# Expert tiles between the last steps of an attention block: a plan for 44 of 70 tiles, and a second plan for the rest

## The chip, the cores and the metric

The kernel runs on one core of a Trainium2 chip. The metric is device time in microseconds (us) of one execution; a smaller one is better. Before the change the median of three runs is 575.94 us (573.38 to 578.72).

## The reference

The input is `x`, 32 batches of 256 rows of 128 features. All arithmetic is in float32.

```python
def reference(x, ...):
    h = tok(x)                           # windows of 5 rows: h[t] = sum_k x[t+k] @ W[k] + b; 252 tokens a batch
    h = h + attn(layernorm(h))           # attn: norm, 8 heads of 16, causal softmax, output projection, its own residual
    h = h + ffn(layernorm(h))
    return h

def ffn(xt):                             # 32 * 252 = 8064 tokens, 8 experts
    probs = softmax(xt @ Wr + br)        # the router
    G, idx = max(probs), argmax(probs)
    eo = relu(xt @ W1[idx] + b1[idx]) @ W2[idx] + b2[idx]
    return G * eo
```

## The kernel before, in words

**The steps.** The first part goes over the 32 batches in 39 steps (`NB + LAST`). In step i each engine works on several batches at once, each at another stage: the tokeniser for batch i+1, the projections for batch i, the scores and their row maxima (`scores`, `row_max`) for batch i-2, the transposed scores, their exponentials and the causal mask (`scores_T` L1111, `exp_scores` L577, `keep_causal` L485) for i-4, heads, output projection and second norm for i-5, router logits and one-hot for i-6, ranks, positions and the scatter for i-7. A step is written as eight turns, one for each head (`hd`), and each engine's queue runs in the order in which it is written. From step 34 on no scores are left, from step 36 on no exponentials either, and the last step has only the ranks and the scatter of batch 31.

**Bins.** The router gives each token an expert. `ranks` and `positions` (DVE, L908) work out the slot of each token in its expert's bin, `own_position` (L913) moves `next_slot`, and GpSimd scatters the records (normed token, residual, gate, token number) of a batch to HBM by two indirect DMAs (`scatter`, L535). `norm_factor2` (GpSimd, L519 to L524) gives the factor of the second norm, and `normalise2` on ScalarE, a transpose, `logits` and the one-hot on VectorE (L888) follow it. What follows for the next batch comes one step later.

**The plan.** When all 32 batches have positions, VectorE writes the ends of the bins (`tail_i`, L973), then works out by a chain of small operations (L974 to L988) for each of 70 tiles its row in the bins and its expert (`row_i`, `expert_i`). `passed` and `skipped` have 70 x 8 elements. SyncE and ScalarE write a block of empty records behind each bin (`fill_tails`, L339 to L341, four DMAs each). The biases b_1 are transposed by TensorE and copied (L990).

**The tiles.** A tile is 128 records of one expert. `pipeline_b` runs 70 of them on five engines, each in its own order. SyncE loads a tile (L431, ring of 16). TensorE transposes it (L1281), multiplies with W1 (L1288, the hidden matmul) and W2 (L1294, the y matmul). ScalarE copies the transpose (`tT`, L709) and applies relu (`hidT`, L714). VectorE copies the expert's 385 columns (`expert`, L998), adds b_2 (`y_part`, L1003) and applies gate and residual (`y`, L1012). GpSimd writes 128 rows of the output by an indirect DMA (L562, ring of 8). Every fourth tile VectorE and SyncE load four numbers of the plan into registers (`load_values`, L309). The transpose, the hidden result and y each have two PSUM banks. In one turn TensorE takes the transpose of tile t, the hidden matmul of t-1 and the y matmul of t-2:

```python
def step_b(t):                                       # TensorE, before
    tp(ps[:, 0 + t.r % 2, 0:128], tile_in[:, t.r % RING, 0:D], ident[:])
    b = t.lag(1); mm(ps[:, 2 + c, 0:128], expert[:, b.r % 4, 0:D], tT[:, c, :])
    b = t.lag(2); mm(ps[:, 6 + c, 0:D], hidT[:, c, :], expert[:, b.r % 4, D:2 * D])
```

VectorE adds b_2 for tile t-3 and writes y for t-4 in the turn in which it copies the expert of tile t.

## Time and profile before

| | |
|---|---|
| median of three runs | 575.94 us (573.38 to 578.72) |
| the profiled execution | 572.63 us |
| its span, first to last instruction | 570.9 us |
| mean granted clock of TensorE | 0.934 |
| busy: TensorE, VectorE, ScalarE, GpSimd | 84%, 74%, 61%, 68% |

The profile is one execution. Times inside it are microseconds from the start of its span, and durations are compared with the span, not with the median. PE is TensorE (PEld its weight loads), DVE VectorE, ACT ScalarE, POOL GpSimd, SP SyncE; a q behind a name is that engine's queue of register, DMA and branch instructions. A float32 matmul shows as two records. The granted clock is a share of 2.4 GHz: 1.00 is that level and 0.50 is 1.2 GHz.

### The profile page before, as it was taken

Reading aid. Unit: us, or ns where it says so; the run is one execution under the profiler, and the core shown is the slowest. Engines: PE = TensorE matmul, PEld = TensorE weight load, DVE = VectorE, ACT = ScalarE, POOL = GpSimd, SP = SyncE. Lnnn points to the kernel's source line nnn. Section 1 sums busy time; section 2 is a strip of 40 time slices with the busy share of each in tenths; the row PEclk is TensorE's granted clock in tenths of the full one; section 3 lists DMA queues with packets and bytes.
Section 4 is the critical chain, followed back from the end, with each engine's and each line's share of the span. In section 5 each row is a group of like instructions: output and inputs, shape, how many; then the busy total and the mean of one; then the engine's idle time right before and its main releaser. Section 6 shows DMA issues by size and latency. Waiting matters only on the chain.

```text
span 570.9 us, 17437 instructions
## 1 busy us (share of the span) xinstructions
PE 478.3 (84%) x4393; PEld 391.9 (69%) x4393; DVE 423.8 (74%) x1587; ACT 348.6 (61%) x910; POOL 386.4 (68%) x767
## 2 busy tenths in 40 slices
PE   6668999999999999999999999999888427777650
PEld 5547788777888887778888877788765216556540
DVE  6356778888888888888888888888884536666650
ACT  1344677777777777777777777777765216554430
POOL 6231566777777877777777776777877416777774
PEclk9897999999999999999999999999998659987875
DMA  3253455454444444344444443433411146555530
GB/s 83 58 144 93 126 156 149 132 160 113 124 120 128 132 138 124 110 119 122 117 120 135 136 122 116 119 110 112 145 51 39 38 142 174 162 153 156 143 91 15
DMA packets 67456, 67.44 MB, mean 118 GB/s; under 512 B 35139, under 2 KB 58447, under 8 KB 67410
## 3 DMA queue, kind: packets, MB, share of 16 engines
q1 hardware_dynamic: 60498, 53.92, 33.5%
q0 software_dynamic: 6336, 12.47, 6.9%
q10 hardware_dynamic: 576, 0.53, 0.3%
q8 instruction: 19, 0.31, 0.2%
q14 instruction: 27, 0.22, 0.1%
HBM read 40.46 MB, written 26.48 MB: 117 GB/s over the span
## 4 chain that ended last, share of the span: by engine, by line
PE 50%; DVE 13%; issue 12%; ACT 9%; DMA 6%; POOL 3%; DVEq 3%; SPq 2%; ACTq 1%; POOLq 0%
PE ps L1054 13%; PE ps L1073 5%; PE ps L1080 4%; PE ps L1111 3%; DMA out_dram<-y,tile_in 3%; PE ps L1099 3%; PE ps L1097 3%; ACT P L577 3%; DVE rest L798 2%; DVEq L309 2%; PE ps L1148 2%; PE ps L1124 2%; PE ps L1095 2%; PE ps L1163 2%; POOL out_dram L562 2%
## 5 line engine op out<-in xcount | busy, mean ns | idle before, releaser
L485 POOL TENSOR_SCALAR_AFFINE_SELECT P<-P 126x252 f32<-126x252 f32 x256 | 103.9, 418 | 79.8 <-ACT P L577 66.3
L577 ACT ACTIVATE P<-ps 126x378 f32<-126x378 f32 x256 | 122.9, 483 | 48.0 <-PE ps L1113 47.8
L765 DVE TENSOR_REDUCE nmax<-ps 126x3 f32<-126x378 f32 x256 | 137.1, 546 | 15.5 <-PE ps L1099 12.6
L562 POOL DMA_INDIRECT out_dram<-y,tile_in x70 | 69.5, 992 | 35.4 <-DVE y L1012 18.6
L1054 PE MATMUL ps<-tok_w_sb,xT 128*126 128x128 f32 x640 | 86.0, 285 | 2.3 <-DMA tok_b_sb<-in_L_tok_b_dram 1.7
L1054 PEld LDWEIGHTS ps<-tok_w_sb,xT 128*126 128x126 f32 x640 | 80.4, 200 | 3.3 <-DMA tok_b_sb<-in_L_tok_b_dram 2.1
L535 POOL DMA_INDIRECT bins<-rec,slot x64 | 67.3, 1051 | 21.7 <-issue 11.2
L1111 PE MATMUL ps<-Q,K 99*126 99x252 bf16 x256 | 74.5, 292 | 4.8 <-ACT P L577 2.7
L1099 PE MATMUL ps<-causal,ident_bf 126*126 126x252 bf16 x256 | 70.5, 275 | 0.0
L1097 PE MATMUL ps<-K,Q 96*126 96x252 bf16 x256 | 70.3, 275 | 0.0
L1095 PE MATMUL ps<-K,Q 96*126 96x126 bf16 x256 | 59.0, 230 | 5.2 <-DVE nmax L765 3.3
L1288 PE MATMUL ps<-tT,expert 128*128 128x128 f32 x140 | 37.4, 354 | 22.5 <-DVE expert L998 22.4
L1113 PE MATMUL ps<-Q,K 99*126 99x126 bf16 x256 | 55.8, 218 | 0.0
L1111 PEld LDWEIGHTS ps<-Q,K 99*126 99x126 bf16 x256 | 34.7, 136 | 21.7 <-ACT P L577 11.2
L714 ACT ACTIVATE hidT<-ps,expert 128x128 f32<-128x128 f32 x70 | 25.8, 368 | 34.2 <-PE ps L1288 31.0
L1288 PEld LDWEIGHTS ps<-tT,expert 128*128 128x128 f32 x140 | 25.4, 226 | 30.8 <-DVE expert L998 26.7
L998 DVE COPY expert<-experts 128x385 f32 x70 | 25.7, 371 | 26.4 <-issue 26.4
L1124 PE MATMUL ps<-P,V 126*32 126x252 f32 x512 | 41.2, 394 | 2.0 <-POOL P L485 2.0
L1095 PEld LDWEIGHTS ps<-K,Q 96*126 96x126 bf16 x256 | 34.8, 136 | 8.8 <-DVE nmax L765 5.4
L1113 PEld LDWEIGHTS ps<-Q,K 99*126 99x126 bf16 x256 | 35.3, 138 | 2.1
L597 ACT ACTIVATE qk<-ps,qk_bias 128x252 f32<-128x252 f32 x64 | 26.6, 467 | 15.8 <-PE ps L1073 15.8
L1097 PEld LDWEIGHTS ps<-K,Q 96*126 96x126 bf16 x256 | 35.4, 138 | 0.2
(164 smaller groups left out, 1227.4 us busy)
## 6 DMA issues: line engine op xcount, KB each, us to landing
splits<-parts SPq DMA_DIRECT2D x96, 126.0 KB, 2.3
Q<-splits SPq DMA_DIRECT2D x96, 126.0 KB
K<-splits SPq DMA_DIRECT2D x96, 126.0 KB
tile_in<-bins SPq DMA_DIRECT2D x70, 129.0 KB, 2.3
xt<-in_x_dram SPq DMA_DIRECT2D x32, 128.0 KB, 2.8
out_dram<-y,tile_in POOLq DMA_INDIRECT x70, 2.3
experts<-in_L_ffn_W_dram SPq DMA_DIRECT2D x2, 512.0 KB
bins<-rec,slot POOLq DMA_INDIRECT x64
```

The lines of the kernel that those rows point to most:

```text
L485: g.affine_select(out=diag, in_=diag, compare_op=ALU.is_ge, fill=0.0, base=0, pattern=[[0, 2], [1, HALF]], channel_multiplier=-1).then_inc ...
L535: g.indirect_dma_start(bins, bass.IndirectOffsetOnAxis(ap=slot[0:HALF, c, n:n + 1], axis=0), rec[0:HALF, c, n, :], None, bounds_check=E * ...
L562: g.indirect_dma_start(out.rearrange("b t u -> (b t) u"), bass.IndirectOffsetOnAxis(ap=tile_in[:, t.r % RING, IDCOL:REC].bitcast(I32), axi ...
L577: a.activation(P[0:HALF, hd, :], ps[0:HALF, TRN + hd % 2, 0:TRI], ACT.Exp).then_inc(exp_sb, 1)
L765: v.tensor_reduce(nmax[0:HALF, b.r % 2, :, 0, hd], ps[0:HALF, NAT + hd % 2, 0:TRI].rearrange("p (c s) -> p c s", c=3), AX.X, ALU.max, nega ...
L1054: last = mm(ps[0:HALF, M1, n * D:(n + 1) * D], xT[:, b.r % 2, n * HALF + k:(n + 1) * HALF + k], tok_w_sb[:, k, :], start=(k == 0), stop=(k ...
L1095: mm(ps[0:HALF, bank, 0:HALF], Q[0:ROWS, c, hd, 0:HALF], K[0:ROWS, c, hd, 0:HALF], start=True, stop=False, skip_group_check=True)
L1097: mm(ps[0:HALF, bank, HALF:TRI], Q[0:ROWS, c, hd, HALF:T], K[0:ROWS, c, hd, :], start=False, stop=False, skip_group_check=True)
L1099: mm(bass_diag(ps[0:HALF, bank, 0:TRI]), ident_bf[0:HALF, 0:HALF], causal[0:HALF], start=False, stop=True, skip_group_check=True).then_inc ...
L1111: mm(ps[0:HALF, bank, 0:T], K[0:MROWS, c, hd, 0:HALF], Q[0:MROWS, c, hd, :], start=True, stop=True, skip_group_check=True)
L1113: mm(ps[0:HALF, bank, T:TRI], K[0:MROWS, c, hd, HALF:T], Q[0:MROWS, c, hd, HALF:T], start=False, stop=True, skip_group_check=True).then_in ...
L1288: mm(ps[:, 2 + c, 0:128], expert[:, b.r % 4, 0:D], tT[:, c, :], start=True, stop=True).then_inc(hid_ps, 1)
```

## The change

Once 26 batches have positions, at least 44 of the 70 tiles are full whatever the rest of the tokens does (`SURE`). In step 33 VectorE makes a plan for those 44 (L970 to L993 of the new file), between the turns of heads 1 and 2; SyncE then loads tiles 0 to 7, and 8 to 15 in step 34. Tiles run in steps 34 to 38: two a step in 34 and 35 (`NARROW`, transpose and hidden result share one bank), four a step in 36 to 38, so 16 tiles (`STEP_TILES`). The other 54 follow after the steps as written-out code without loops. After step 38 VectorE writes `tail_i` and makes the second plan for tiles 44 to 69. SyncE issues the loads of tiles 16 to 19 ahead of its pads, and those of 20 to 43 behind them; only those from 44 on wait for the second plan, all scatters and all pads. ScalarE's four pads stand between tiles 19 and 20. The transpose and y have one bank each now, the hidden result two, and TensorE's turn is y(t-2), hidden(t-1), transpose(t). GpSimd's output DMAs of tiles 0 to 12 stand in steps 35 to 38.

```diff
+    PLAN_STEP = NB + 1
+    TILE_STEP, WIDE_STEP = PLAN_STEP + 1, PLAN_STEP + 3
+    NARROW = 2 * (WIDE_STEP - TILE_STEP)
+    STEP_TILES = NARROW + 4 * (NB + LAST - WIDE_STEP)
+    KNOWN = PLAN_STEP - LAST
+    SURE = (KNOWN * T - E * 127 + 127) // 128
...
+        TILE_T, TILE_H, TILE_Y = NAT + 1, TRN, M1
...
+                if isinstance(i.k, int) and i.n == PLAN_STEP:
+                    sp.wait_ge(s_rows, 1)
+                    for n in range(4):
+                        sp.wait_ge(scattered[n], 16 * 2 * len(range(n, KNOWN, 4)))
+                    load_tiles(0, RING // 2)
+                if isinstance(i.k, int) and i.n == TILE_STEP:
+                    load_tiles(RING // 2, STEP_TILES)
...
+            load_tiles(STEP_TILES, STEP_TILES + GROUP)
             fill_tails(sp, 0)
+            load_tiles(STEP_TILES + GROUP, SURE)
+            sp.wait_ge(s_rows, 2)
...
+                    if isinstance(i.k, int) and i.n >= WIDE_STEP - 1 and hd % 2:
+                        t = step_tile(i.n, hd) - 3
+                        if t >= 0:
+                            tile_out(t)
...
+            for t in range(STEP_TILES, TILES + 1):
+                if t == STEP_TILES + GROUP:
+                    fill_tails(act, 1)
+                tile_turn(t)
...
+            def plan(first, count):
+                rows, places = slice(first, first + count), slice(0, count)
+                round_up = 127.0 if first else 0.0
+                link(v.scalar_tensor_tensor(count_i[:], next_slot[0:1], round_up - 127.0, bin_start[0:1], ALU.add, ALU.subtract))
...
+            def finish(t):
+                tile_done(dve, y_ps, t)
+                tile_done(dve, y_sb, t - 2)
+                v.tensor_tensor(y_part[:, t % 2, :], ps[:, TILE_Y, 0:D], expert[:, t % 4, 2 * D:3 * D], ALU.add).then_inc(y_half, 1)
+                tile_done(dve, y_half, t)
+                slot_done(dve, y_out, t - Y_RING)
+                v.scalar_tensor_tensor(y[:, t % Y_RING, :], y_part[:, t % 2, :], tile_in[:, t % RING, GATE:GATE + 1],
+                                       tile_in[:, t % RING, D:2 * D], ALU.mult, ALU.add).then_inc(y_sb, 1)
...
+            def tile_step(n, hd):
+                if n == PLAN_STEP and hd == 1:
+                    dve.wait_ge(slots_moved, KNOWN)
+                    plan(0, SURE)
+                    first_bias()
...
+            def tile_y(t):
+                tile_done(pe, hid_sb, t)
...
+                tile_done(pe, y_half, t - 1)
+                mm(ps[:, TILE_Y, 0:D], hidT[:, t % 2, :], expert[:, t % 4, D:2 * D], start=True, stop=True).then_inc(y_ps, 1)
+
+            def tile_turn(t):
+
+                if t - 2 >= NARROW:
+                    tile_y(t - 2)
+                if NARROW <= t - 1 < TILES:
+                    tile_hid(t - 1)
+                if t < TILES:
+                    tile_T(t)
```

The order of instructions on an engine shows three places. First TensorE over the last tiles, before; L1281 is the transpose, L1288 the hidden matmul, L1294 the y matmul.

```order
L1281 MATMUL ps<-ident,tile_in 128x128 [waits tT_sb,t_in4]
L1288 MATMUL ps<-tT,expert 128x128 [waits hid_sb,tT_sb,expert_sb]
L1294 MATMUL ps<-expert,hidT 128x128 [waits y_half,hid_sb]
L1281 MATMUL ps<-ident,tile_in 128x128 [waits tT_sb,t_in5]
L1288 MATMUL ps<-tT,expert 128x128 [waits hid_sb,tT_sb,expert_sb]
```

The same place after, where L1306 is the transpose, L1325 the y matmul and L1316 the hidden one:

```order
L1306 MATMUL ps<-ident,tile_in 128x128 [waits tT_sb,t_in4]
L1325 MATMUL ps<-expert,hidT 128x128 [waits y_half,hid_sb]
L1316 MATMUL ps<-tT,expert 128x128 [waits hid_sb,tT_sb,expert_sb]
L1306 MATMUL ps<-ident,tile_in 128x128 [waits tT_sb,t_in5]
L1325 MATMUL ps<-expert,hidT 128x128 [waits y_half,hid_sb]
```

The y matmul moved from the end of a turn to its start, so it comes right behind the transpose.

Second VectorE from the one-hot of batch 31 (step 37, head 7) to its positions (step 38, head 2), before:

```order
L883 TENSOR_REDUCE first<-hit 126x2
L888 TENSOR_TENSOR onehot<-hit,first 126x16
L897 TENSOR_REDUCE lsum<-lexp 126x2
L901 RECIPROCAL rec<-lsum 126x2
L908 TENSOR_TENSOR pos<-ps,next_slot 126x16
L913 TENSOR_TENSOR next_slot<-ps,next_slot 126x8
```

and after, with `y_part` and `y` of tiles 9 and 10, and a register load and the expert of tile 12:

```order
L921 TENSOR_TENSOR onehot<-hit,first 126x16
L1016 TENSOR_TENSOR y_part<-ps,expert 128x128
L1019 SCALAR_TENSOR_TENSOR y<-y_part,tile_in 128x128
L930 TENSOR_REDUCE lsum<-lexp 126x2
L934 RECIPROCAL rec<-lsum 126x2
L321 TENSOR_LOAD expert_i
L321 ISA x8
L1010 ISA
L1010 COPY expert<-experts 128x385
L1016 TENSOR_TENSOR y_part<-ps,expert 128x128
L1019 SCALAR_TENSOR_TENSOR y<-y_part,tile_in 128x128
L941 TENSOR_TENSOR pos<-ps,next_slot 126x16
```

Two instructions became nine, plus a register load, between the one-hot and the positions.

Third GpSimd between the factor of batch 30 (step 35) and that of batch 31 (step 36), before:

```order
L519 TENSOR_SCALAR neg_m<-mv 126x2 [waits mv2_sb,z3_sb]
L520 TENSOR_SCALAR var_e<-mv 126x2
L522 TENSOR_TENSOR rstd<-var_e,neg_half 126x2 [waits pool_var2]
L524 TENSOR_TENSOR neg_mz<-neg_m,rstd 126x2 [waits pool_rstd2]
L535 DMA bins<-rec,slot 65664x258 [waits z3_sb,id_sb,slot_sb,gate_sb]
L535 DMA bins<-rec,slot 65664x258
L519 TENSOR_SCALAR neg_m<-mv 126x2 [waits mv2_sb,z3_sb]
```

and after, where L553 is the output DMA and L545 the scatter:

```order
L534 TENSOR_TENSOR neg_mz<-neg_m,rstd 126x2 [waits pool_rstd2]
L553 DMA out_dram<-y,tile_in 8064x128 [waits y_sb] x2
L545 DMA bins<-rec,slot 65664x258 [waits z3_sb,id_sb,slot_sb,gate_sb]
L553 DMA out_dram<-y,tile_in 8064x128 [waits y_sb]
L545 DMA bins<-rec,slot 65664x258
L553 DMA out_dram<-y,tile_in 8064x128 [waits y_sb]
L529 TENSOR_SCALAR neg_m<-mv 126x2 [waits mv2_sb,z3_sb]
```

Four output DMAs came between the two factors, beside the two scatters.

## Rows read from the trace of the kernel before

**Rows 1.** Windows: stretch, busy us (count) PE, PEld, DVE, ACT, POOL, clock, DMA, GB/s

```profile
448.20:455.70 7.50, 3.08 (x15) 2.39 (x15) 3.04 (x22) 1.46 (x4) 3.42 (x6) 0.50 0.12 35
...
470.50:497.00 26.50, 21.08 (x131) 16.79 (x130) 18.32 (x72) 16.25 (x52) 17.95 (x18) 0.98 0.62 176
497.00:555.50 58.50, 38.88 (x211) 33.21 (x210) 35.69 (x133) 25.98 (x84) 44.71 (x46) 0.81 0.49 136
```

**Rows 2.** Timeline of VectorE, the plan: start us, us, what [idle <-releaser]

```profile
455.73 0.15 DVE L973 CAST tail_i<-next_slot 1x8 int32<-1x8 f32 x1
455.80 0.15 DVE L974 TENSOR_TENSOR count_i<-next_slot,bin_start 1x8 int32<-1x8 f32 x1
...
456.64 0.72 DVE L980 TENSOR_TENSOR passed<-tiles_end,tile_no 1x560 f32<-1x560 f32 x1
...
460.15 0.15 DVE L990 COPY experts<-ps 128x8 f32<-128x8 f32 x1
```

**Rows 3.** GpSimd's output DMAs: one-line view (min/median/max ns), then the last in the timeline

```profile
L562 POOL DMA_INDIRECT out_dram<-y,tile_in x70: 966/972/1167, 473.9 to 563.4; - x70
...
563.38 0.97 POOL L562 DMA_INDIRECT out_dram<-y,tile_in  x1 [0.30 <-issue]
```

**Rows 4.** Timeline of VectorE, tiles: the first y_part, a register load, the last y

```profile
470.51 0.29 DVE L1003 TENSOR_TENSOR y_part<-ps,expert 128x128 f32<-128x128 f32 x1 [6.28 <-PE ps L1294]
...
474.81 0.35 DVE L1012 SCALAR_TENSOR_TENSOR y<-y_part,tile_in 128x128 f32<-128x128 f32 x1
476.21 0.36 DVE L998 COPY expert<-experts 128x385 f32 x1 [1.06 <-issue]
476.49 0.28 DVE L1003 TENSOR_TENSOR y_part<-ps,expert 128x128 f32<-128x128 f32 x1
...
555.50 0.35 DVE L1012 SCALAR_TENSOR_TENSOR y<-y_part,tile_in 128x128 f32<-128x128 f32 x1 [0.18 <-DMA out_dram<-y,tile_in]
```

**Rows 5.** Timeline of VectorE and TensorE in steps 33 and 34

```profile
418.67 0.55 DVE L765 TENSOR_REDUCE nmax<-ps 126x3 f32<-126x378 f32 x1 [0.50 <-PE ps L1099]
...
425.82 0.17 DVE L901 RECIPROCAL rec<-lsum 126x2 f32<-126x2 f32 x1
...
426.51 0.30 PE L1111 MATMUL ps<-Q,K 99*126 99x252 bf16 x1
```

**Rows 6.** Timeline of tiles: TensorE at the low clock, then one turn at full clock

```profile
468.45 0.77 PE L1288 MATMUL ps<-tT,expert 128*128 128x128 f32 x2
...
469.25 0.63 PE L1288 MATMUL ps<-tT,expert 128*128 128x128 f32 x2
...
469.68 0.79 PE L1294 MATMUL ps<-expert,hidT 128*128 128x128 f32 x2
...
476.63 0.49 PE L1288 MATMUL ps<-tT,expert 128*128 128x128 f32 x2 [0.71 <-DVE expert L998]
...
476.96 0.42 PE L1294 MATMUL ps<-expert,hidT 128*128 128x128 f32 x2
...
477.16 0.37 ACT L714 ACTIVATE hidT<-ps,expert 128x128 f32<-128x128 f32 x1 [0.94 <-PE ps L1288]
477.22 0.27 PE L1281 MATMUL ps<-ident,tile_in 128*128 128x128 f32 x1
...
477.52 0.27 ACT L709 COPY tT<-ps 128x128 f32<-128x128 f32 x1
```

**Rows 7.** Timeline: GpSimd's factors of batches 30 and 31, VectorE before `tail_i`

```profile
442.81 0.23 POOL L524 TENSOR_TENSOR neg_mz<-neg_m,rstd 126x2 f32<-126x2 f32 x1
...
448.33 0.19 POOL L519 TENSOR_SCALAR neg_m<-mv 126x2 f32<-126x2 f32 x1 [1.58 <-DVE mv L856]
...
454.10 0.18 DVE L888 TENSOR_TENSOR onehot<-hit,first 126x16 bf16<-126x16 f32 x1
...
454.95 0.17 DVE L908 TENSOR_TENSOR pos<-ps,next_slot 126x16 f32<-126x16 f32 x1 [0.40 <-PE ps L1198]
```

**Rows 8.** Timeline of ScalarE's queue: the four pads

```profile
456.81 3.84 ACTq L341 DMA_DIRECT2D bins<-blank  x4
```

More of the change, by code:

```diff
@@ L218, in build @@
         pool_rstd2 = sem("pool_rstd2")
-        s_plan = sem("s_plan")
+        s_rows, s_experts = sem("s_rows"), sem("s_experts")
         s_tail = sem("s_tail")
@@ L310, in load_values, with tile_done, slot_done, step_tile @@
                                                             min_val=0, max_val=max_val)[1]
-        def pipeline_b(eng, step, upto, lag=0, table=None, max_val=0):
-            start = RING
-            loops = (TILES - start) // RING
-            rest = start + loops * RING
-            def steps(k, first, at, count):
-                values = []
-                for j in range(count):
-                    t = Row(k, first + j - lag, RING)
-                    if table is not None and j % GROUP == 0 and (first + j < TILES or not isinstance(k, int)):
-                        values += load_values(eng, table, at + j, min(GROUP, TILES - first - j) if isinstance(k, int) else GROUP,
-                                              max_val)
-                    if t.live(TILES + upto):
-                        step(t, *values[j:j + 1])
-            steps(0, 0, 0, start)
-            with eng.Fori(0, loops) as k:
-                steps(k, start, k * RING + start, RING)
-            steps(0, rest, rest, TILES + upto - rest)
+        def tile_done(eng, s, t):
+            if t >= 0:
+                eng.wait_ge(s, t + 1)
+        def slot_done(eng, ring, t):
+            if t >= 0:
+                eng.wait_ge(ring[t % len(ring)], 16 * (t // len(ring) + 1))
+        def step_tile(n, hd):
+            return NARROW + 4 * (n - WIDE_STEP) + hd // 2
         def fill_tails(eng, first):
@@ L455, in _ @@
             g.memset(one_e[:], 1.0)
+            g.memset(capped[:], 0.0)
+            g.memset(done[:], 0.0)
             link(g.memset(before[:], 1.0))
@@ new lines, in first_bias, with copy_expert @@
+            def first_bias():
+                dve.wait_ge(b1T_ps, 1)
+                v.tensor_copy(experts[:, :, 3 * D], ps[:, TILE_Y, 0:E]).then_inc(b1T_sb, 1)
+                dve.wait_ge(b1T_sb, 1)
+            tile_experts = {}
+            def copy_expert(t):
+                if t % GROUP == 0:
+                    dve.wait_ge(s_experts, 1 if t < SURE else 2)
+                    for m, e in enumerate(load_values(dve, expert_i, t, min(GROUP, TILES - t), E - 1)):
+                        tile_experts[m] = e
+                tile_done(dve, y_half, t - 4)
+                v.tensor_copy(expert[:, t % 4, :],
+                              experts[:, bass.ds(tile_experts[t % GROUP], 1), :].rearrange("p a c -> p (a c)")).then_inc(expert_sb, 1)
@@ L991, in _ @@
-            dve.wait_ge(s_plan, 2)
-            dve.wait_ge(b1T_sb, 1)
-            def step_b(t, e=None):
-                if t.live(TILES):
-                    wait(dve, y_half, t.lag(4), rows=TILES)
-                    v.tensor_copy(expert[:, t.r % 4, :], experts[:, bass.ds(e, 1), :].rearrange("p a c -> p (a c)")).then_inc(expert_sb, 1)
-                b = t.lag(3)
-                if b.live(TILES):
-                    wait(dve, y_ps, b, rows=TILES)
-                    wait(dve, y_sb, b.lag(2), rows=TILES)
-                    v.tensor_tensor(y_part[:, b.r % 2, :], ps[:, 6 + b.r % 2, 0:D],
-                                    expert[:, b.r % 4, 2 * D:3 * D], ALU.add).then_inc(y_half, 1)
-                b = t.lag(4)
-                if b.live(TILES):
-                    wait(dve, y_half, b, rows=TILES)
-                    u = b.lag(Y_RING)
-                    if not (isinstance(u.k, int) and u.n < 0):
-                        wait_dma(dve, y_out, u, rows=TILES)
-                    v.scalar_tensor_tensor(y[:, b.r % Y_RING, :], y_part[:, b.r % 2, :], tile_in[:, b.r % RING, GATE:GATE + 1],
-                                           tile_in[:, b.r % RING, D:2 * D], ALU.mult, ALU.add).then_inc(y_sb, 1)
@@ L1015, in _ @@
-            pipeline_b(dve, step_b, upto=4, table=expert_i, max_val=E - 1)
+            plan(SURE, TILES - SURE)
+            for t in range(STEP_TILES, TILES + 2):
+                tile_turn(t)
         @block.tensor
```

229 lines of the change are left out of this document (152 added, 77 removed).

## The prediction

> **What bounds the kernel now.** I read the windows first, then the timeline of the last 120 us engine by engine, then the one-tile view of the output DMA. Up to step 33 the four compute engines work together. After that there are three stretches. Steps 34 to 38 (426 to 455.7 us) are a drain: fewer and fewer batches are live, and by its last 7.5 us TensorE's granted clock is 0.50, the 1.2 GHz level [rows 1]. Then nothing but the plan runs: VectorE writes `tail_i` at 455.73, is done with the plan at 460.30 [rows 2], and the pads, the register loads and the first load of a tile follow, so that the first y_part starts at 470.5. Last come 70 expert tiles. There GpSimd sets the pace: one output DMA is 0.97 us, the middle of 70 cases, and 0.30 us of issue stand ahead of each, 1.27 together [rows 3]. VectorE is through at 555.85 [rows 4], GpSimd at 564.35, and the last 6.55 us to 570.9 are the landing of the last rows and the end of the program. So 70 tiles cost 70 x 1.27 = 89 us on GpSimd, behind a gap of some 15 us in which no engine has a tile.
>
> **What goes.** The gap (VectorE's `tail_i` at 455.73 to the first y_part at 470.5), and 13 of 70 output DMAs, which now stand inside the steps. What is late next is either GpSimd (57 DMAs at 1.27 us) or the chain of one tile through the engines, which the change makes tighter. I work out where `tail_i` lands, then the tiles behind it.
>
> **The first plan, in step 33.** The old plan with its copy of b_1 takes from 455.80 to 460.30, 4.5 us [rows 2]. Four of its ops run over 560 elements; one is 0.72 long (456.64), some 0.76 with the link to the next, while the small ones before it take (456.64 - 455.80)/5 = 0.17 each. Over 352 elements I put the four at 0.55 (in proportion between 0.17 and 0.76), so 0.84 less; three small ops are new, 0.5 more: 4.2 us. They stand behind the second row_max, where VectorE idled 0.50 us before the third [rows 5] and not again in that step. TensorE needs those maxima two heads later, so the rest shows: **+3.7 us**. Bounds: 1.5 (if TensorE's lead hides two heads) and 4.7.
>
> **Steps 34 and 35, two tiles each.** VectorE is free for the tiles at 425.99 and TensorE comes to the first hidden matmul when it would now start L1111 at 426.51 [rows 5]; both move by the 3.7. VectorE needs a register load (1.06 us idle) and the start of the copy to its end, 0.28 to 0.36 [rows 4], so TensorE waits about 1.0 us. Four hidden matmuls add 0.27 to 0.3 each to TensorE's queue (one follows another op at 0.26 to 0.33 [rows 6]), two pairs of y and transpose at the end of a step 0.55 each, and one relu of 0.37 stands ahead of an exp: 1.0 + 1.2 + 1.1 + 0.4 = **+3.7 us**. The other transposes and copies fall into waits that are there now. Bounds 0 and 7.
>
> **Steps 36 and 37, four tiles each.** On GpSimd the factor for batch 31 (448.33) now stands behind four output DMAs and two scatters; its predecessor ended at 443.04 [rows 7]. 6 x 1.27 = 7.6 us from 443.04 gives 450.7 against 448.33: **+2.3 us** over the 7.4 above. In step 37 the relu and copy of a tile (0.37 + 0.27) and one copy of expert weights (0.27) stand in the chain from the transpose of batch 31 to its one-hot; 0.2 comes back if the clock is up: **+0.7**. The bounds are -1 (the clock at 2.4 GHz where it was at 0.50) and 5.
>
> The Trainium skill, "SBUF — State Buffer", section "SBUF: two separate sides", speaks against just this spot: DMAs that GpSimd issues are held up while VectorE runs an fp32 copy from SBUF to SBUF. The rows show the 70 output DMAs at 0.966 / 0.972 / 1.167 us with a copy of expert weights beside nearly each [rows 3]. By the rule four of them would be 0.36 longer, 1.4 us more in all; by the row nothing, and I go by the row.
>
> **Step 38.** Between the one-hot (454.10) and the positions (454.95) of batch 31 VectorE spends 0.85 us [rows 7]. Now it also does two finishes of a tile, a register load and a copy: 2 x 0.6 + 1.06 + 0.3 = 2.6, of which 0.3 falls into the wait that is there: **+2.3**. After the positions stand three more finishes at the pace of the tile chain (1.22, below), 3.6 us where 0.78 were: **+2.8**. Bounds for both 3 and 7. So `tail_i` comes at 455.73 + 3.7 + 3.7 + 2.3 + 0.7 + 2.3 + 2.8 = **471.2 us**.
>
> **The second plan.** From `tail_i` to its end 4.57 us now [rows 2]; four ops over 208 elements at 0.40 instead of 0.76, less 1.4; two small ops more, 0.35; no copy of b_1, less 0.15: 3.4. Then a register load and the copy up to the next y_part, 1.06 + 0.28 [rows 4]: y_part of tile 14 at **476.0**.
>
> **The rate of a tile afterwards.** This is the term that decides. Before, TensorE's turn is transpose(t), hidden(t-1), y(t-2) with two banks each, so a result has a turn to get ready. Now it is y(t-2), hidden(t-1), transpose(t). At the full clock hidden to relu is 0.53 (476.63, 477.16), relu 0.37, the copy behind it 0.27, to the next hidden 0.05: 1.22 us around the loop; y after relu and then hidden is as long (0.53 + 0.37 + 0.05 + 0.27) [rows 6]. Each fourth turn VectorE loads registers: y_part to y_part is 0.33 + 1.40 + 0.28 = 2.01 (474.81 to 476.21 to 476.49 [rows 4]), and y(t-1) waits for it until 2.01 + 0.33 = 2.34 where the loop would be there at 1.98: 0.36. A group is 4 x 1.22 + 0.36 = 5.24, **1.31 us a tile**, just above GpSimd's 1.27, which is the floor. At the 1.2 GHz level the hidden matmul is 0.77 long (468.45) where it was 0.49, so hidden to relu is 0.80, and one pair follows another at 0.43 (469.25, 469.68) [rows 6]: 0.80 + 0.37 + 0.05 + 0.43 = 1.65. 55 intervals from tile 14 to 69 are 72.1 us at 1.31. I take 9 us at the low clock (behind the plan and behind the pads): 9/1.65 x 0.34 = 1.9. ScalarE's four pad DMAs, 3.84 us [rows 8], and a first register load of about 0.9 now stand in the middle of the tiles, where some 0.95 of slack exists (0.59 in the loop, 0.36 of the load): 3.8. Together **77.8 us**, last y_part at 553.8.
>
> **The end.** y_part 0.33, y 0.35, GpSimd 0.05 + 0.97, then the same 6.55: 562.0 us. That is 8.9 under the span of 570.9. The profiled execution took 572.63, so 563.7; the median of the runs is 575.94, 1.0058 times that execution, so I forecast **567 us**, 1.5% less.
>
> **Rivals.**
> (a) TensorE's clock stays at the low level through the tiles. For it: 0.81 granted in 497 to 555.5 us, where TensorE stops for each register load, and 0.50 wherever the engine is idle [rows 1]; the new loop leaves TensorE short waits in every tile. Against it: 0.98 in 470.5 to 497, with the same register loads. All 55 intervals at 1.65 give 90.8 instead of 74.0: 578.8, or 584 us as a median, **slower** by 1.4%. It decides from (570.9 - 562.0 + 74.0)/55 = 1.51 us a tile upwards. The Trainium skill, "TensorE: Matmul & The Clock Gate", section "A second HAM failure mode: psum-queue depth-cycling", has this rule: small idles between groups of matmuls, from cycling through PSUM banks, make the clock swing between its levels.
> (b) The steps hide nothing: each of 16 turns costs its 1.22, with 3.7 for the plan and 4.2 for four register loads, 27.4 us instead of 15.5. Then the span is 573.9, the median 579 us, **no change**. For it: all queues are in order and the tile's ops wait for each other across three engines, in the midst of a chain that waits as well. Against it: VectorE is busy for 3.0 and ScalarE for 1.5 of the 7.5 us from 448.2 to 455.7 [rows 1].
> (c) The steps hide all but the first plan and step 38, 8.8 us instead of 15.5: span 555.3, median 560 us. For it the same row; against it GpSimd's six DMAs in a row.
> (d) The change doesn't do much of what its words say: of 44 tiles that are known early only 16 stand in steps. That is in the order already and in my sum.
>
> **How the numbers follow.** My forecast 0.48, (a) 0.17, (b) 0.20, (c) 0.15. The forecast's own range is 561 to 573 (the bounds above, mostly not all at one end). To hold 8 in 10 the range goes to 557 below, most of (c), and to 582 above, all of (b) and the milder half of (a). A measurement tells about 1% from no change, 570.2 and 581.7. Faster: 0.15 of (c) and 0.40 of mine, 0.55; slower: most of (a) and 0.06 of (b), 0.20; within 1%: 0.25.
>
> **What would show it.** Right: `tail_i` within 2 us of 471, tile copies of expert weights from step 34 on, y_part every 1.22 us with a longer one each fourth, GpSimd waiting for VectorE's y and no longer "issue", the last output DMA 1 us behind the last y. Wrong: a granted clock near 0.5 over the tiles (a), `tail_i` beyond 478 (b) or before 467 (c), an idle of more than 4.5 us for the second plan, or tiles that wait for their loads behind SyncE's pads.

## The result, and the profile after

The changed kernel takes **584.29 us** (median of four, 582.76 to 591.54), against 574.66 us for the kernel before on the same chip (571.20 to 578.72): **1.6% slower**, ratio 1.016, 95% interval 1.008 to 1.023. I had forecast 567. The profiled execution is the longest of the four, 591.54 us, span 589.8, because its start-up was long: up to step 33 the code is the same, and it was 6 us later there than in the profile of before. So I measure every kernel here from one row that all of them have, the positions of batch 24 on VectorE, to the end of the span. That is 589.8 - 404.29 = 185.5 us after the change, and 570.9 - 398.15 = 172.75 before: **+12.8 us** between the two profiles, where the medians differ by 9.6. Some executions are longer than the others of their kernel, at a lower clock: the ratios in this document leave them out, the medians are over all, and the profiles of the changed kernel, filler_half and combo_plan34 are of such executions.

The row of batch 24 in VectorE's timeline before (start, duration, engine, line, operation, tiles and shapes, idle before it and what ended it); that of batch 31 stood in [rows 7]:

```profile
398.15 0.16 DVE L908 TENSOR_TENSOR pos<-ps,next_slot 126x16 f32<-126x16 f32 x1
```

And the rows of batches 24 and 31 in the same view after:

```profile
404.29 0.17 DVE L941 TENSOR_TENSOR pos<-ps,next_slot 126x16 f32<-126x16 f32 x1
...
474.23 0.17 DVE L941 TENSOR_TENSOR pos<-ps,next_slot 126x16 f32<-126x16 f32 x1
```

The steps now end 17 us later behind that row (`tail_i` 74.5 us behind it, 57.6 before), which is what the gap and 16 tiles were to be bought with. The second plan, from VectorE's timeline after; its parts stood in [rows 2] and its register load in [rows 4]:

```profile
478.83 0.15 DVE L1102 CAST tail_i<-next_slot 1x8 int32<-1x8 f32 x1
...
480.70 0.36 DVE L982 TENSOR_TENSOR skipped<-passed,skip 1x208 f32<-1x208 f32 x1
...
482.23 0.17 DVE L988 TENSOR_SCALAR expert_i<-expert_f 1x26 int32<-1x26 f32 x1
483.87 0.36 DVE L1010 COPY expert<-experts 128x385 f32 x1 [1.47 <-issue]
484.14 0.28 DVE L1016 TENSOR_TENSOR y_part<-ps,expert 128x128 f32<-128x128 f32 x1
```

The gap of 14.8 us from `tail_i` to the next y_part has become 5.3. The gain is there; it is lost behind it. The windows after (columns as in [rows 1], the granted clock is the third number from the right):

```profile
456.00:466.00 10.00, 5.87 (x43) 5.24 (x43) 7.42 (x39) 3.77 (x13) 7.66 (x10) 0.91 0.34 93
466.00:476.00 10.00, 7.46 (x33) 6.27 (x32) 6.33 (x31) 3.95 (x14) 7.43 (x8) 0.50 0.22 65
476.00:486.00 10.00, 5.43 (x20) 3.85 (x20) 6.67 (x28) 1.76 (x7) 7.08 (x7) 0.50 0.38 120
486.00:496.00 10.00, 5.59 (x20) 4.14 (x20) 3.54 (x13) 1.92 (x9) 5.05 (x5) 0.50 0.74 203
496.00:581.00 85.00, 70.81 (x247) 51.13 (x246) 46.42 (x148) 25.93 (x99) 47.91 (x50) 0.50 0.35 99
```

From 466 us to the end TensorE is granted 1.2 GHz and nothing else, where [rows 1] had 0.98 and 0.81. It is not an idle engine: 70.8 of 85 us are busy. What a tile looks like there, in the timeline:

```profile
504.90 0.80 PE L1325 MATMUL ps<-expert,hidT 128*128 128x128 f32 x2 [0.24 <-ACT hidT L680]
...
505.49 0.64 PE L1316 MATMUL ps<-tT,expert 128*128 128x128 f32 x2
...
505.92 0.42 PE L1306 MATMUL ps<-ident,tile_in 128*128 128x128 f32 x1
...
506.16 0.37 ACT L680 ACTIVATE hidT<-ps,expert 128x128 f32<-128x128 f32 x1 [1.16 <-PE ps L1316]
506.43 0.26 ACT L675 COPY tT<-ps 128x128 f32<-128x128 f32 x1
...
506.58 0.80 PE L1325 MATMUL ps<-expert,hidT 128*128 128x128 f32 x2 [0.24 <-ACT hidT L680]
```

One y matmul follows another at 506.58 - 504.90 = 1.68 us. Relu stands between the hidden matmul and the y matmul of its tile, and only a transpose is there to cover it: ScalarE sits idle for 1.16 us until the hidden result is there, TensorE for 0.24 until relu is. Each fourth tile takes 1.79 (VectorE's register load), a group of four 6.83. The same groups in part 5 of the page (busy, mean ns | idle before, and on what):

```profile
L553 POOL DMA_INDIRECT out_dram<-y,tile_in x70 | 68.9, 984 | 48.6 <-issue 30.0
L1325 PE MATMUL ps<-expert,hidT 128*128 128x128 f32 x140 | 52.7, 478 | 28.2 <-ACT hidT L680 14.9
L680 ACT ACTIVATE hidT<-ps,expert 128x128 f32<-128x128 f32 x70 | 25.6, 366 | 80.6 <-PE ps L1316 70.1
L1016 DVE TENSOR_TENSOR y_part<-ps,expert 128x128 f32<-128x128 f32 x70 | 20.2, 289 | 30.9 <-PE ps L1325 30.7
```

GpSimd's output DMAs are as long as in [rows 3], but they come every 1.68 us with the tiles and not every 1.27: at this rate it is the tile chain that they wait for.

### The profile page after: what moved, and what is told of

It reads as the page before. It is cut to its first block, busy times and chain, and to the rows that moved or that the text cites. A ratio compares the mean times of both kernels' runs of the same rounds, so it can differ in the third digit from the quotient of the medians.

```text
span 589.8 us, 17156 instructions
## 1 busy us (share of the span) xinstructions
PE 515.0 (87%) x4393; PEld 416.1 (71%) x4393; DVE 435.2 (74%) x1603; ACT 340.8 (58%) x910; POOL 387.6 (66%) x769
## 4 chain that ended last, share of the span: by engine, by line
PE 54%; DVE 13%; issue 11%; ACT 9%; DMA 4%; DVEq 3%; SPq 2%; POOL 2%; ACTq 1%; POOLq 0%
PE ps L1144 11%; PE ps L1325 6%; PE ps L1163 5%; PE ps L1170 3%; PE ps L1201 3%; PE ps L1189 3%; PE ps L1187 3%; PE ps L1316 3%; DVEq L321 2%; PE ps L1185 2%; DVE nmax L798 2%; ACT P L592 2%; PE ps L1253 2%; PE ps L1214 2%; PE ps L1238 2%
## 5 line engine op out<-in xcount | busy, mean ns | idle before, releaser
L553 POOL DMA_INDIRECT out_dram<-y,tile_in x70 | 68.9, 984 | 48.6 <-issue 30.0
L1144 PE MATMUL ps<-tok_w_sb,xT 128*126 128x128 f32 x640 | 87.7, 289 | 1.9 <-DMA tok_b_sb<-in_L_tok_b_dram 1.3
L1144 PEld LDWEIGHTS ps<-tok_w_sb,xT 128*126 128x126 f32 x640 | 82.4, 205 | 2.7 <-DMA tok_b_sb<-in_L_tok_b_dram 1.7
L545 POOL DMA_INDIRECT bins<-rec,slot x64 | 66.8, 1044 | 21.2 <-issue 11.2
L1201 PE MATMUL ps<-Q,K 99*126 99x252 bf16 x256 | 74.9, 292 | 4.3 <-ACT P L592 2.5
L1325 PE MATMUL ps<-expert,hidT 128*128 128x128 f32 x140 | 52.7, 478 | 28.2 <-ACT hidT L680 14.9
L1187 PE MATMUL ps<-K,Q 96*126 96x252 bf16 x256 | 71.9, 281 | 0.0
L1325 PEld LDWEIGHTS ps<-expert,hidT 128*128 128x128 f32 x140 | 33.8, 300 | 52.3 <-ACT hidT L680 44.3
L1201 PEld LDWEIGHTS ps<-Q,K 99*126 99x126 bf16 x256 | 35.1, 137 | 20.5 <-ACT P L592 10.2
L1185 PEld LDWEIGHTS ps<-K,Q 96*126 96x126 bf16 x256 | 35.5, 139 | 14.0 <-DVE nmax L798 4.8
L1316 PE MATMUL ps<-tT,expert 128*128 128x128 f32 x140 | 42.7, 407 | 2.1 <-DVE expert L1010 2.1
L1010 DVE COPY expert<-experts 128x385 f32 x70 | 26.4, 380 | 23.7 <-issue 23.7
L1016 DVE TENSOR_TENSOR y_part<-ps,expert 128x128 f32<-128x128 f32 x70 | 20.2, 289 | 30.9 <-PE ps L1325 30.7
L1316 PEld LDWEIGHTS ps<-tT,expert 128*128 128x128 f32 x140 | 36.3, 317 | 2.3 <-DVE expert L1010 2.3
```

The lines of the kernel that those rows point to most:

```text
L545: g.indirect_dma_start(bins, bass.IndirectOffsetOnAxis(ap=slot[0:HALF, c, n:n + 1], axis=0), rec[0:HALF, c, n, :], None, bounds_check=E * ...
L553: g.indirect_dma_start(out.rearrange("b t u -> (b t) u"), bass.IndirectOffsetOnAxis(ap=tile_in[:, t % RING, IDCOL:REC].bitcast(I32), axis= ...
L1144: last = mm(ps[0:HALF, M1, n * D:(n + 1) * D], xT[:, b.r % 2, n * HALF + k:(n + 1) * HALF + k], tok_w_sb[:, k, :], start=(k == 0), stop=(k ...
L1185: mm(ps[0:HALF, bank, 0:HALF], Q[0:ROWS, c, hd, 0:HALF], K[0:ROWS, c, hd, 0:HALF], start=True, stop=False, skip_group_check=True)
L1187: mm(ps[0:HALF, bank, HALF:TRI], Q[0:ROWS, c, hd, HALF:T], K[0:ROWS, c, hd, :], start=False, stop=False, skip_group_check=True)
L1201: mm(ps[0:HALF, bank, 0:T], K[0:MROWS, c, hd, 0:HALF], Q[0:MROWS, c, hd, :], start=True, stop=True, skip_group_check=True)
```

## The experiments

Two questions. What makes a tile 1.7 us long: the turn (theory 1), the single banks (theory 2), or the clock that the tiles start with (theory 3)? And what would the change be worth without that? The column "stretch" is the one above, positions of batch 24 to the end of the span; "tiles" is from the 15th y_part to the last, 55 intervals; both are read from the profile. Ratio and interval are against the kernel before on the same chip, the medians are of 4 to 10 runs of each changed kernel and 4 to 19 of the kernel before.

| kernel | median us | ratio (95%) | stretch | tiles |
|---|---|---|---|---|
| before | 574.66 to 576.61 | | 172.8 | 68.8 |
| changed | 584.29 | 1.016 (1.008 to 1.023) | 185.5 | 96.6 |
| order_back | 571.58 | 0.993 (0.988 to 0.997) | 169.4 | 78.9 |
| filler | 570.98 | 0.995 (0.990 to 0.999) | 169.0 | 79.8 |
| before_y_first | 603.44 | 1.050 (1.043 to 1.056) | 199.1 | 92.7 |
| pads_first | 586.62 | 1.018 (1.011 to 1.026) | 183.2 | 93.3 |
| filler_half | 578.77 | 1.000 (0.995 to 1.005) | 180.1 | 90.7 |
| combo | 563.35 | 0.979 (0.971 to 0.986) | 162.8 | 70.6 |
| combo_plan34 | 564.10 | 0.980 (0.973 to 0.986) | 166.7 | 70.9 |
| combo_no_step | 572.37 | 0.995 (0.991 to 0.998) | 171.5 | 69.7 |
| filler_before | 574.80 | 1.001 (0.997 to 1.004) | 174.7 | 69.2 |
| spread | 560.59 | 0.976 (0.967 to 0.984) | 161.0 | 74.9 |
| spread_plain | 567.09 | 0.985 (0.978 to 0.992) | 166.5 | 81.4 |
| spread_step_filler | 560.58 | 0.976 (0.968 to 0.984) | 160.5 | 75.0 |

**order_back: the turn alone, in the changed kernel.**

```diff
             for t in range(STEP_TILES, TILES + 2):     # TensorE
-                tile_turn(t)
+                if t < TILES:
+                    tile_T(t)
+                if t - 1 < TILES:
+                    tile_hid(t - 1)
+                tile_y(t - 2)
...
-                tile_turn(t)                           # ScalarE
+                if t < TILES:
+                    tile_copy(t)
+                tile_relu(t - 1)
```

> The changed kernel, with only the turn of the tiles behind the steps put back: TensorE takes transpose(t), hidden(t-1), y(t-2) and ScalarE copy(t), relu(t-1); the single banks for the transpose and y stay. In the changed kernel the y_part of tile 14 to that of tile 69 took 96.7 us, 1.76 a tile. Theory 1 (the new turn y, hidden, transpose makes the loop hidden, relu, y, hidden, and TensorE's short waits in it keep the clock at 0.50): a tile then costs what GpSimd needs, 1.28 us, so 55 of them 70 to 76 and the time about 20 us less than the changed kernel, near 564. Theory 2 (the single banks for transpose and y are what holds TensorE): the time stays within 4 us of the changed kernel. Theory 3 (the clock is low for what happened ahead of the tiles, whatever the turn): 1.5 to 1.6 a tile at a clock of 0.50, some 8 us less.

The tiles fell from 96.6 to 78.9 us, the stretch by 16.1 and the median by 12.7; theories 2 and 3 as I had put them are out. Theory 1 got the direction and most of the size (78.9 where I said 70 to 76, 12.7 where I said about 20). One group of tiles (8.33 us) holds ScalarE's pads; the rest of what is missing goes with the clock, which no longer sits at its low level but doesn't stay up either (spread_plain, below, prices that). Four of its windows:

```profile
486.00:496.00 10.00, 5.69 (x26) 5.16 (x26) 4.67 (x16) 3.45 (x12) 5.13 (x6) 0.61 0.87 230
496.00:506.00 10.00, 7.50 (x37) 5.89 (x35) 6.38 (x21) 4.92 (x16) 7.01 (x8) 0.83 0.53 152
...
516.00:526.00 10.00, 7.53 (x34) 6.28 (x34) 6.11 (x20) 4.04 (x13) 5.84 (x6) 0.67 0.56 152
...
536.00:546.00 10.00, 7.12 (x37) 5.41 (x35) 6.54 (x22) 4.87 (x16) 7.56 (x8) 0.89 0.57 151
```

TensorE's timeline shows one rise and one fall. L1327 is the y matmul here, L1318 the hidden one:

```profile
519.34 0.77 PE L1327 MATMUL ps<-expert,hidT 128*128 128x128 f32 x2
...
520.58 0.74 PE L1327 MATMUL ps<-expert,hidT 128*128 128x128 f32 x2
...
521.79 0.46 PE L1327 MATMUL ps<-expert,hidT 128*128 128x128 f32 x2
...
523.73 0.49 PE L1318 MATMUL ps<-tT,expert 128*128 128x128 f32 x2 [1.37 <-DVE expert L1012]
...
525.17 0.64 PE L1327 MATMUL ps<-expert,hidT 128*128 128x128 f32 x2
```

At the low clock a tile takes 520.58 - 519.34 = 1.24 us in this turn, and TensorE has no wait until the next register load; within that stretch its matmuls come back to the full clock (0.46 long, where they were 0.77). Behind the wait of 1.37 us for a register load the clock falls again.

**before_y_first: the turn alone, in the kernel before.** Its two PSUM banks each and its later finish stay.

The diff shows TensorE's part, cut to the matmuls; their waits move with them, and on ScalarE relu(t-1) and copy(t) are swapped in the same way.

```diff
             def step_b(t):
-                    tp(ps[:, 0 + t.r % 2, 0:128], tile_in[:, t.r % RING, 0:D], ident[:]).then_inc(tT_ps, 1)
+                    mm(ps[:, 6 + c, 0:D], hidT[:, c, :], expert[:, b.r % 4, D:2 * D], start=True, stop=True).then_inc(y_ps, 1)
...
                     mm(ps[:, 2 + c, 0:128], expert[:, b.r % 4, 0:D], tT[:, c, :], start=True, stop=True).then_inc(hid_ps, 1)
...
-                    mm(ps[:, 6 + c, 0:D], hidT[:, c, :], expert[:, b.r % 4, D:2 * D], start=True, stop=True).then_inc(y_ps, 1)
+                    tp(ps[:, 0 + t.r % 2, 0:128], tile_in[:, t.r % RING, 0:D], ident[:]).then_inc(tT_ps, 1)
```

> The kernel before with one edit: in the loop over the 70 tiles TensorE takes y(t-2), hidden(t-1), transpose(t), and ScalarE relu(t-1), copy(t). Two banks each, VectorE's lag and everything ahead of the tiles stay. Theory 1 (the turn): the tiles go from 1.3 to 1.65 us and the clock to 0.50, 70 x 0.3 = 20 to 25 us slower than before. Theory 2 (the single banks) or theory 3 (what stands ahead of the tiles): the same as before within 3 us.

28 us slower by the medians, 26 by the stretch. Two banks don't help: a tile of 521.42 - 519.75 = 1.67 us and the same clock as in the changed kernel, in a kernel in which only the order on TensorE and ScalarE was touched. First TensorE and ScalarE in its timeline, then its windows:

```profile
519.75 0.80 PE L1283 MATMUL ps<-expert,hidT 128*128 128x128 f32 x2 [0.24 <-ACT hidT L710]
...
521.01 0.37 ACT L710 ACTIVATE hidT<-ps,expert 128x128 f32<-128x128 f32 x1 [1.16 <-PE ps L1290]
...
521.42 0.80 PE L1283 MATMUL ps<-expert,hidT 128*128 128x128 f32 x2 [0.24 <-ACT hidT L710]
```

```profile
496.00:556.00 60.00, 50.91 (x178) 36.90 (x179) 29.83 (x108) 18.51 (x72) 34.20 (x36) 0.50 0.41 113
```

**filler: the clock alone.** Extra work that no output uses.

```diff
             for t in range(STEP_TILES, TILES + 2):
                 tile_turn(t)
+                for _ in range(4):
+                    mm(ps[0:HALF, MID, 0:HALF], ones_bf[:], before[:], start=True, stop=True)
```

> The changed kernel with extra work that no output uses: four bf16 matmuls of 126 columns into an unused PSUM bank behind each turn of tiles behind the steps. They take away TensorE's waits, not the loop. If the clock is the reason why my rate of 1.31 us a tile was missed, it comes to 1.00 in the tiles and a tile to 1.31 to 1.40: 18 to 22 us less than the changed kernel. If the loop is slow whatever the clock, or if the clock doesn't rise, the tiles stay at 1.7 us or get longer by the four matmuls (0.2 to 0.4 a tile, 10 to 20 us more).

The clock came to 1.00 and the tiles to 79.8 us, 16.8 less, though TensorE does more. The timeline of this kernel, in which L1428 is the fillers, and its windows:

```profile
526.62 0.49 PE L1325 MATMUL ps<-expert,hidT 128*128 128x128 f32 x2
...
526.95 0.39 PE L1316 MATMUL ps<-tT,expert 128*128 128x128 f32 x2
...
527.28 0.39 PE L1428 MATMUL ps<-before,ones_bf 128*126 128x126 bf16 x4
527.38 0.37 ACT L680 ACTIVATE hidT<-ps,expert 128x128 f32<-128x128 f32 x1 [0.65 <-PE ps L1316]
...
527.79 0.49 PE L1325 MATMUL ps<-expert,hidT 128*128 128x128 f32 x2
```

```profile
496.00:556.00 60.00, 45.20 (x392) 39.64 (x392) 40.15 (x129) 22.37 (x86) 43.28 (x44) 1.00 0.41 116
```

A tile takes 527.79 - 526.62 = 1.17 us at the full clock. The turn of a register load takes 1.99, so a group 5.50 instead of 6.83.

**filler_half: is the low clock inherited, or does the turn make it?** The four fillers stand only behind turns 16 to 39 (`range(4 if t < 40 else 0)`).

> The changed kernel (turn y, hidden, transpose) with the four fillers only behind the turns of tiles 16 to 39; from tile 40 on it is the changed kernel again. With fillers all through, the clock was 1.00 from 496 us to the end and a group of four tiles took 5.50 us; without any, 0.50 and 6.83. If the clock of the changed kernel stays at its low level only because it starts the tiles there (the state ahead of them), it stays at 1.00 behind tile 40, at 5.2 to 5.5 a group. If the turn itself lets the clock fall, it is back at 0.50 within a few groups behind tile 40 and a group takes 6.83.

The last filler runs at 518.28. The next tiles still run at the full clock, with 1.20 and 0.35 us of wait ahead of y, then the clock is down and stays down. Its windows, and two of its y matmuls in the timeline:

```profile
516.00:518.00 2.00, 1.76 (x18) 1.49 (x16) 1.75 (x7) 1.05 (x4) 1.26 (x2) 1.00 0.37 101
518.00:520.00 2.00, 1.50 (x14) 1.12 (x12) 0.65 (x2) 0.98 (x4) 1.70 (x2) 1.00 0.69 195
520.00:522.00 2.00, 0.83 (x6) 0.62 (x6) 1.81 (x6) 0.53 (x3) 1.09 (x3) 1.00 0.48 129
522.00:524.00 2.00, 1.76 (x7) 1.35 (x8) 1.30 (x5) 0.59 (x3) 1.70 (x2) 0.53 0.54 174
524.00:526.00 2.00, 1.76 (x8) 1.35 (x8) 0.64 (x2) 0.52 (x2) 1.28 (x3) 0.50 0.21 46
```

```profile
520.82 0.46 PE L1325 MATMUL ps<-expert,hidT 128*128 128x128 f32 x2 [1.20 <-DVE y_part L1016]
...
521.96 0.67 PE L1325 MATMUL ps<-expert,hidT 128*128 128x128 f32 x2 [0.35 <-ACT hidT L680]
```

The groups of four are 5.50 with fillers, then 6.23, then 6.83 to the end. So it is not what stood ahead of the tiles: the turn had the clock here, lost it behind the first register load without fillers, and did not get it back. The fall itself is no mark of this turn, for order_back shows one too (behind 1.37 us of wait); what this turn lacks is the return.

**pads_first: the term for ScalarE's pads.** `if t == STEP_TILES + GROUP:` becomes `if t == STEP_TILES:` ahead of `fill_tails(act, 1)`.

> The changed kernel with ScalarE's four pads ahead of tile 16 instead of between tiles 19 and 20. If they cost what I charged (3.8 us in the middle of the tiles) and are covered by the second plan at the new place, 3 to 4 us less. If the low clock or the loads of tiles are what the tiles wait for there, no difference beyond 1 us.

In the trace the one long group (10.17 us where the others are 6.83) is gone and the tiles take 3.3 us less; the stretch is 2.3 us shorter, as the steps took 0.7 more and the gap behind `tail_i` 0.2. The medians (586.62 and 584.29, four runs each) don't show it: the start-up alone differs by 8 us between the profiles of this study (positions of batch 24 at 396.1 to 404.3). This is why the column "stretch" is there.

**combo: turn, fillers and pads together.**

> The changed kernel with three edits at once: the turn put back (transpose, hidden, y), the four bf16 fillers behind each turn, and ScalarE's pads ahead of tile 16. From the first positions row that VectorE shows behind 395 us (batch 24) to the end of the span, which leaves the start-up out, it took 172.8 us before the change, 185.5 in the changed kernel, 169.4 with the turn put back and 169.0 with fillers alone. If the rate of a tile is now set by GpSimd's 1.27 us (0.97 and 0.30 of issue), a group of four takes 5.1 to 5.2 instead of 5.50 with fillers alone (13 groups: 4 to 5 us less), and the pads give back 3.3: about 161 us, some 564 us as a median. If the chain of a tile sets the rate even at the full clock and with this turn, a group stays at 5.5 and the stretch at 165 to 166.

**2.1% faster than before**, near the 564 us expected (the stretch is 162.8, I had said 161). The tiles take 70.6 us, 1.28 each: GpSimd's rate, with the single banks and the tight finish of the change. So theory 2 is out at the full clock too. Its windows:

```profile
490.00:520.00 30.00, 22.33 (x209) 20.62 (x207) 21.59 (x70) 14.34 (x47) 21.64 (x23) 1.00 0.60 175
520.00:550.00 30.00, 22.92 (x212) 20.89 (x211) 21.55 (x70) 14.42 (x46) 22.55 (x23) 1.00 0.37 105
```

**filler_before: does the kernel before lose anything by its clock?** Fillers behind its turns.

> The kernel before with the four bf16 fillers behind each turn of its 70 tiles, which no output uses. In 497 to 555.5 us its clock was 0.81, and its tiles were still paced by GpSimd at 1.27 us. If GpSimd alone sets the rate there, the clock goes to 1.00 and the time stays within 2 us of before. If the low stretches of the clock cost it something too (groups of four tiles at 4.8 to 5.5 us where GpSimd needs 5.1), 3 to 6 us faster.

No. The clock rose to 0.94 (not 1.00) in 490 to 550 us (0.88 and 0.84 before in the two halves) and the tiles stayed at 69.2 us. Where GpSimd sets the pace, TensorE's clock is free to fall.

**combo_no_step: what are 16 tiles in the steps worth?** `TILE_STEP, WIDE_STEP = NB + LAST, NB + LAST`, both plans at their places.

> The kernel called combo with both plans at their places, but no tile inside the steps: all 70 stand behind them. It prices the tiles in the steps. The steps then end 57.6 + 5.5 = 63 us after the positions of batch 24, instead of 74.5, and 70 tiles at 1.28 instead of 54 stand behind: 11.5 less and 20.5 more, some 9 us slower than combo, near the 172.8 us of before. If tiles in the steps cost nearly what tiles behind them do (1.28 each), within 3 us of combo.

8.7 us slower than combo by the stretch, 9.0 by the medians. (SyncE's first loads behind the steps are of tiles 8 to 11 here.) `tail_i` comes 62.5 us behind batch 24's positions here, 74.6 in combo: the 16 tiles cost 12.1 us in the steps, 0.76 each, and 1.28 each behind them. And 62.5 against 57.6 before is the price of the first plan, 4.9 us.

**combo_plan34: the first plan a step later.** `PLAN_STEP = NB + 2`, `SURE = 44`, so 12 tiles in the steps.

> The kernel called combo with the first plan a step later, in step 34, where no scores are left (27 batches known, still 44 tiles in it), and 12 tiles in the steps instead of 16. The stall of the first plan was 5.5 us in step 33, 3.7 by my sum. If it is the place that makes it cost, most of it goes, and the four tiles that move behind the steps cost their 1.28 each there (5.1) less what they cost in the steps (11.5 us for 16, 0.7 each, 2.9): 4 to 5 less and 2.3 more, 2 to 3 us faster than combo. If the plan stops TensorE for as long in step 34, 2 us slower than combo.

A miss. The positions of batches 26 and 27 stand 11.6 us apart, 7.55 before, so the plan stops the steps for 4.1 us there, just as it does in step 33 (batches 25 and 26 stand 13.96 us apart in combo_no_step, 9.85 before). With four more tiles behind the steps the stretch of its profile is 3.9 us longer than combo's, but the medians, 564.10 and 563.35, don't show a difference.

**spread: the plans drawn out.** Each operation of the plans is put in a list and one is issued behind each piece of VectorE's work; the wait for its predecessor stands ahead of it, not behind it.

```diff
-            def link(ins):
-                chain[0] += 1
-                ins.then_inc(s_plan2, 1)
-                dve.wait_ge(s_plan2, chain[0])
+            def link(make, done=None):
+                def run():
+                    if chain[0]:
+                        dve.wait_ge(s_plan2, chain[0])
+                    if done is None:
+                        chain[0] += 1
+                    make().then_inc(s_plan2 if done is None else done, 1)
+                todo.append(run)
...
                         if b.live():
                             stage(b, *rest_of)
+                            next_op()
```

> The kernel called combo with both plans drawn out over VectorE's queue: of the first plan one operation behind each piece of work of step 33 from the third row_max on, of the second plan one behind each expert copy and each finish of tiles 14 to 21. Work and results are the same. In combo the first plan held up step 33 by 4.9 us (against the kernel before), and from tail_i to the next y_part went 5.65 us. If these are waits that nothing needs so early, the first falls to 1 to 3 us, the second to 1.5 to 2.5: from batch 24's positions to the end 155.5 to 158 instead of 162.75, a median near 558. If GpSimd or the drain sets the pace there anyway, less than 2 us.

Less than half of what was expected: the stretch is 161.0, 1.8 less than combo's, where I had said 155.5 to 158. From batch 24's positions to batch 31's went 67.7 us, 70.0 in combo: 2.3 came from the first plan. The second gave nothing. VectorE has its next y_part 1.86 us behind `tail_i` as expected, but the tiles stop right behind it, as its timeline shows:

```profile
471.32 3.82 ACTq L343 DMA_DIRECT2D bins<-blank  x4
...
475.24 0.27 ACT L675 COPY tT<-ps 128x128 f32<-128x128 f32 x1 [4.64 <-issue]
...
475.65 0.45 PE L1322 MATMUL ps<-ident,tile_in 128*128 128x128 f32 x1 [3.16 <-ACT tT L675]
```

ScalarE's four pads had lain beside the second plan. With the plan gone, they are the gap of the tile chain: the first group behind `tail_i` is 10.13 us, 6.33 in combo. GpSimd, which sets the pace, hardly feels that gap. It still has output DMAs and scatters in its queue, back to back at 0.30 us of issue until 477.8:

```profile
476.84 0.97 POOL L553 DMA_INDIRECT out_dram<-y,tile_in  x1 [0.30 <-issue]
478.56 0.97 POOL L553 DMA_INDIRECT out_dram<-y,tile_in  x1 [0.75 <-issue]
...
483.76 0.97 POOL L553 DMA_INDIRECT out_dram<-y,tile_in  x1 [1.47 <-DVE y L1030]
```

What it idles beyond 0.30 us ahead of its DMAs adds up to 4.2 us from `tail_i` to the end, and to 3.6 in combo.

**spread_plain: spread without fillers**, so with nothing that the reference doesn't need.

> The kernel called spread without the fillers, so that no work is done that the reference does not need: turn put back, pads ahead of tile 16, plans drawn out. The fillers were worth about 3.3 us in combo (162.75 against 169.4 less 3.3 for the pads). If the clock falls behind the tiles' register loads as in order_back, 2 to 5 us slower than spread, near 561. If the shorter gap keeps the clock up, the same as spread.

5.5 us longer than spread by the stretch and 6.5 by the medians, somewhat more than the 2 to 5 expected (81.4 against 74.9 in the tiles), and **1.5% faster than before**. It has the swinging clock of order_back, 0.69 over the tiles in its windows, where spread has 1.00:

```profile
480.00:547.00 67.00, 52.57 (x233) 42.92 (x231) 43.97 (x148) 29.36 (x94) 44.88 (x46) 0.69 0.50 143
```

**spread_step_filler: fillers also in steps 37 and 38**, four at each head.

> The kernel called spread with four fillers also at each head of steps 37 and 38, where combo's clock was 0.50 (460 to 480 us). If the low clock is what makes those steps long, 1 to 3 us less than spread. If they wait for GpSimd's DMAs and VectorE's register loads, the clock rises or not and the time stays within 1 us, or the fillers stand in the way (64 of them, 0.1 each at the full clock) and it is 1 to 3 us slower.

The clock went from 0.50 to 1.00 in 460 to 470 us and the stretch from 161.0 to 160.5. GpSimd is busy for 7.87 of these 10 us (7.74 in spread) and has nothing but its 0.30 us of issue ahead of each DMA: it sets the pace there, not TensorE.

## Why the prediction was wrong

From batch 24's positions to the end I had predicted 172.75 - 8.9 = 163.9 us; it is 185.5. The 21.6 us of error, by the terms of the sum:

- **The steps** (plan 1, steps 34 to 38): +15.5 us predicted, 74.54 - 57.58 = 17.0 measured, 1.5 off. The first plan was 3.7 in my sum and costs 4.9 (combo_no_step). The slack of 0.5 that I had subtracted is there; the plan itself is longer, 4.67 us on VectorE where I had 4.2, which puts the next batch back by 4.1, and 0.8 more comes later in the steps. The three finishes behind the positions were to take 3.6 and take 4.6 at the low clock; in spread_step_filler, at the full one, they take 3.7.
- **The second plan**: 4.8 us predicted, 5.3 measured. The register load is 1.47 here, I had 1.06. That row was a short one: over the 18 such waits of the kernel before the mean is 1.47 (26.4 us in all).
- **The end**: 8.2 predicted, 9.0 measured. GpSimd's last DMA starts 0.87 us behind the end of the last y, where I had 0.05.
- **The tiles**: 77.8 us predicted, 96.6 measured, **18.8 of the 21.6 us**. The step that failed is "I take 9 us at the low clock". It was not 9 us but all of it.

Inside that term the two loops were sized right: 1.22 us at the full clock and 1.65 at the low one, against 1.17 (with fillers) and 1.68. Too small was the turn of a register load, 1.58 in my sum and 1.99 at the full clock (filler), 0.1 us a tile. The pads cost 3.3 where I had 3.8. What decides is which of the two levels holds, and here I took the clock of the old turn, 0.98 in 470.5 to 497 [rows 1], as evidence for the new one. That row belongs to TensorE working ahead of GpSimd on tiles that overlap. In the new turn every tile has a wait of TensorE. before_y_first and filler_half show that with this turn the clock stays at 0.50, or falls there, and does not come back. The turn costs by itself, too: at the low clock a tile takes 1.68 us where the old turn takes 1.24 (order_back), and at the full clock a group still takes 5.50 (with fillers) where GpSimd needs 5.1. At the low clock it takes 6.83.

So **rival (a)** was the case, and its sum (all 55 intervals at 1.65, 584 us as a median) stands against 584.29. That the two agree so closely is luck: by the stretch the sum of (a) gives 163.9 + 16.8 = 180.7 us, 4.8 less than the 185.5 of the profile, since it has the same errors in the steps, the second plan and the end and no register loads in the tiles. The factor from the profile to the median, 3.4 us, made up for most of it. I had given (a) 0.17, and its price lay outside the range of 557 to 582 that I gave. The row that I set against it was not about this loop; a rival whose condition ("short waits in every tile") the change was sure to bring about deserved more than one whose condition was a guess.

Rival (b) was that the steps hide nothing; they hide 40% (0.76 us a tile of 1.28). Rival (c) fell with it. Rival (d), that only 16 tiles of 44 move, held as said: combo_no_step prices them at 8.7 us.

On the clock, the section that I cited beside rival (a), "A second HAM failure mode: psum-queue depth-cycling" of "TensorE: Matmul & The Clock Gate" in the Trainium skill, has short idles between groups of matmuls make the clock swing. order_back and spread_plain do swing (0.61 to 0.89 in stretches of 10 us). The changed turn doesn't: it is 0.50 in each stretch from 466 us on. Here the measurement decides, and it is worse than the rule. On GpSimd's DMAs beside VectorE's copies I went by the row rather than by "SBUF: two separate sides" ("SBUF — State Buffer", Trainium skill), and the output DMAs of the changed kernel are 966 / 971 / 1164 ns (shortest, middle, longest), as in [rows 3].

What stays open: why transpose, hidden, y lets the clock come back now and then and y, hidden, transpose never does. The runs show that the order on TensorE and ScalarE decides it and that more work in the same turn ends it. The traces show what differs: at the low clock the old turn leaves TensorE no wait between two register loads, and the new one leaves it 0.24 us in each tile. That this wait is what keeps the clock down is argued from that; no run changed the wait alone, with the same matmuls in the same order. Also not tried: ScalarE's pads handed to SyncE in the kernel called spread. An estimate from its trace is 2 us at most: GpSimd idles 1.8 us more than its issues between 478 and 484 us, behind that gap.

## What to carry to other kernels

In a pipeline over engines that issue in order, put first in each turn what the next engine needs longest ahead; the order y, hidden, transpose has the same work and the same lags as transpose, hidden, y and costs 28 us over 70 tiles. Count what stands between a matmul and the one that needs its result: between the hidden and the y matmul of a tile there were three matmuls of other tiles, and now there is one transpose. Before a clock row is used for a changed loop, ask whether the new loop waits in each round: if it does, price it at both levels, and don't let a row of the old loop argue the lower one away. And when two things share a gap (a plan on one engine, DMA issues on another), removing one gives nothing: read which of them ends last, as ScalarE's pads did, and whether the engine that sets the pace waits at all, as GpSimd hardly did.
